# A windowed transformer on eight cores: warm-up matmuls, the handover from attention to the layers, query transfers, weight splits, and the banks of the last mixes

## The chip, the cores and the metric

The kernel runs on the eight NeuronCores of one Trainium2 chip. Each core takes 2 of the 16 sequences and works alone. The time is that of the slowest core, in microseconds of device time. TensorE (PE) multiplies, VectorE (DVE), ScalarE (ACT) and GpSimd (POOL) work element by element, and SyncE (SP) issues most of the transfers. Each engine runs its own instructions in order and waits on semaphores for the others.

## The reference

An input of 16 sequences of 256 tokens by 128 numbers passes three residual parts. The first two are attention with 16 heads of 8, one causal, one causal plus a second attention over 64 context tokens. The third is a stack of six layers, and most of the time is spent there:

```python
def attn_layer(x, Wqkv, qs, ksc, Wo):
    q, k, v = heads(x @ Wqkv)            # 16 heads of 64
    q = l2norm(q) * qs
    k = l2norm(k) * ksc
    q = q * cos * scale + rotate_half(q) * sin * scale
    k = k * cos * inv + rotate_half(k) * sin * inv
    out = local_attention(q, k, v)       # windows of 32 tokens: own and previous
    return out @ Wo

def ffn_layer(x, g, bln, W1, b1, W2, b2):
    xn = layernorm(x) * g + bln
    a, gate = jnp.split(xn @ W1 + b1, 2, -1)
    return a * jax.nn.gelu(gate, approximate=False) @ W2 + b2

for i in range(6):
    x = attn_layer(shift_tokens(x), ...) + x
    x = ffn_layer(shift_tokens(x), ...) + x
```

## The kernel before, in words

`attention_blocks` does the first two parts in 40 **units**. A unit is two heads of one sequence; units 36 to 39 are the last, cross-attention ones. For each unit TensorE forms scores (`scores`), VectorE takes maxima (`highest`), ScalarE exponentials, TensorE transposes the probabilities (`turn`) and every second unit multiplies them with the values (`mix`). Units and other steps take two pairs of PSUM banks in turn (`slot_of`); the table `behind` says which step follows which unit. The weights of layer 0 are prepared here too.

`transformer_layers` does the six layers. An **item** is one layer of one sequence, 12 in all, numbered 0 to 11. The passage numbered `it` in the loops holds the attention of item `it`, the FFN of item `it - 1` and the projections of item `it + 1`; I call that passage "item `it`" below. The first FFN step is the mean (L1981), so its matmul marks the start of a passage. Passage 12 has the last FFN alone.

The projections of an item are eight steps `m`, keys and queries in turn, for four groups of four heads. Each is six matmuls (`project`, with a weight split into a high and a low part), a square on ScalarE (`square`), the sum of its two halves on GpSimd (`add_halves`), two multiplies with the rotary tables on VectorE (`scale`), their sum on GpSimd (`rotate`), the sum of squares on TensorE (`sum_squares`), the inverse norm on ScalarE (`invert_norms`), and the product of both on VectorE (`lay`). Keys then go by a transfer of SP into `k_pairs`, queries by two transfers that ScalarE issues (`pair_queries`) into `q_pairs`. A `lay` of group `j` waits until the transfers of group `j - 2` have landed.

In even passages the next layer's weights are rounded on ScalarE (`round_weights`) and the rest is made on GpSimd (`split_weights`). In odd ones GpSimd makes the tables (`make_tables`) and VectorE copies the FFN weights. The values are mixed into `p_score` (`mix`, eight steps in four pairs), ScalarE and VectorE copy each pair out, and 16 products add up the output (`attend`).

The order of everything is written out by hand, engine by engine; a wait on a semaphore stands ahead of each instruction that needs it.

## Time and profile before

| | us |
|---|---|
| median of 3 runs | 637.2 |
| lowest, highest | 634.0, 677.63 |
| the profiled execution | 634.36 |
| its span on core 6, the slowest | 632.5 |
| spans of the eight cores | 623.5 to 632.5 |
| TensorE busy, core 6 | 584.2 (92%) |
| VectorE busy | 448.6 (71%) |
| ScalarE busy | 372.4 (59%) |
| GpSimd busy | 329.8 (52%) |

A busy share is a mean over stages with different limits. The difference of span and time, 1.86 us, lies outside the recorded instructions. The granted clock is TensorE's as a share of 2.4 GHz; 0.5 is 1.2 GHz.

### The profile page before, as it was taken

To read this page: it belongs to the slowest core of one execution; us is meant where nothing else is said; L and a number is where in the kernel's file an instruction comes from. 1 tells how busy PE (TensorE), PEld (TensorE's weight loads), DVE (VectorE), ACT (ScalarE), POOL (GpSimd) and SP (SyncE) were. 2 spreads that over 40 slices of the span, in tenths; PEclk is the share of its full clock that TensorE was granted. 3 is DMA by queue.
4 is the path that set the end of the run, shared out by engine and by line. 5 is a ranking of instruction groups with operands and counts; after the bars stand their busy time and mean duration, and the time that the engine had idled before them with its cause. 6 is when DMAs were issued, how large, how long until landed. Compare 5 with 4: busy or idle time off the path is not lost. (4 is left out here: it accounts for less than half of the span.)

```text
span 632.5 us, 14625 instructions; the slowest of 8 cores (623.5 to 632.5 us)
## 1 busy us (share of the span) xinstructions
PE 584.2 (92%) x5470; PEld 461.1 (73%) x5470; DVE 448.6 (71%) x904; ACT 372.4 (59%) x730; POOL 329.8 (52%) x314
## 2 busy tenths in 40 slices
PE   8998998978999998979989999899998999999875
PEld 6666675666778787867868788687887878778653
DVE  4577755739895786867869678686786868868622
ACT  3576766636663746637557574666847657475512
POOL 2360000009594772957937777287763977549300
PEclk9799999998899999979999999999999999999997
DMA  8300000015222045130261303513045230402200
GB/s 204 101 3 1 2 2 1 1 36 194 79 67 68 2 114 193 50 85 2 68 238 33 103 1 96 211 42 94 1 117 190 51 86 15 119 3 68 67 1 17
DMA packets 33061, 44.65 MB, mean 71 GB/s; under 512 B 5344, under 2 KB 31968, under 8 KB 32224
## 3 DMA queue, kind: packets, MB, share of 16 engines
q1 hardware_dynamic: 19168, 31.13, 17.4%
q10 hardware_dynamic: 13824, 12.59, 6.0%
q8 instruction: 44, 0.72, 0.5%
q14 instruction: 25, 0.20, 0.1%
HBM read 18.27 MB, written 0.26 MB: 29 GB/s over the span
## 5 line engine op out<-in xcount | busy, mean ns | idle before, releaser
L1164 POOL TENSOR_TENSOR f_sqs<-f_sq 128x256 f32<-128x256 f32 x96 | 78.5, 823 | 150.1 <-ACT f_sq L1288 148.8
L1174 POOL TENSOR_TENSOR f_rot<-f_up,f_vp 128x512 f32<-128x512 f32 x96 | 130.4, 1369 | 19.1 <-DVE f_laid_k L1521 18.7
L1884 PE MATMUL f_plast<-t_y_t,t_w_vo 128*128 128x256 f32 x384 | 90.4, 380 | 0.8 <-ACT t_y_t L1336 0.8
L1181 POOL TENSOR_TENSOR f_prob<-f_prob,f_rden 128x512 f32<-128x512 f32 x48 | 52.5, 1096 | 69.7 <-DVE f_rden L1543 69.7
L1510 DVE TENSOR_TENSOR f_up<-f_pqk,t_straight 128x512 f32<-128x512 f32 x96 | 65.6, 684 | 28.1 <-ACT f_sq L1288 15.3
L1884 PEld LDWEIGHTS f_plast<-t_y_t,t_w_vo 128*128 128x128 f32 x384 | 72.7, 190 | 11.2 <-ACT t_y_t L1336 1.4
L1288 ACT ACTIVATE f_sq<-f_pqk 128x512 f32<-128x512 f32 x96 | 57.1, 596 | 40.0 <-PE f_pqk L1741 36.3
L1739 PE MATMUL f_pqk<-f_xs_hi,t_wqk_hi 128*128 128x256 f32 x192 | 64.4, 336 | 1.1 <-DVE f_vp L1511 1.0
L1511 DVE TENSOR_TENSOR f_vp<-f_pqk,t_crossed 128x512 f32<-128x512 f32 x96 | 65.1, 678 | 0.0
L1783 PE MATMUL f_plast<-f_sqs,t_head_ones 128*128 128x256 f32 x192 | 58.3, 396 | 2.1 <-POOL f_sqs L1164 2.0
L1322 ACT ACTIVATE f_prob<-f_pscore 128x512 f32<-128x512 f32 x48 | 28.8, 599 | 48.0 <-PE f_pscore L1837 47.8
L1866 PE MATMUL f_pscore<-f_prob_t,t_xw 64*128 64x256 f32 x384 | 54.4, 401 | 2.7 <-DVE t_y_t L1550 2.7
L515 ACT ACTIVATE a_prob<-a_ps,a_negmax 128x128 f32<-128x128 f32 (+1 forms) x128 | 47.1, 427 | 16.3 <-DVE a_negmax L669 10.9
L1740 PE MATMUL f_pqk<-f_xs_lo,t_wqk_hi 128*128 128x256 f32 x192 | 54.6, 284 | 0.0
L1521 DVE SCALAR_TENSOR_TENSOR f_laid_k<-f_rn,f_rot 128x512 f32<-128x512 f32 x48 | 42.6, 888 | 16.8 <-ACT f_rn L1300 9.5
L1741 PE MATMUL f_pqk<-f_xs_hi,t_wqk_lo 128*128 128x256 f32 x192 | 54.5, 284 | 0.0
L1828 PE MATMUL f_pscore<-t_k_pairs,t_q_pairs 128*32 128x128 f32 x1536 | 52.1, 279 | 0.0
L1532 DVE TENSOR_REDUCE f_negmax<-f_pscore 128x8 fp32r<-128x512 f32 x48 | 33.1, 689 | 23.8 <-PE f_pscore L1828 23.4
L1866 PEld LDWEIGHTS f_pscore<-f_prob_t,t_xw 64*128 64x128 f32 x384 | 34.0, 186 | 16.1 <-issue 8.0
L1739 PEld LDWEIGHTS f_pqk<-f_xs_hi,t_wqk_hi 128*128 128x128 f32 x192 | 36.5, 190 | 11.7 <-DVE f_vp L1511 7.3
L1828 PEld LDWEIGHTS f_pscore<-t_k_pairs,t_q_pairs 128*32 128x32 f32 x1536 | 43.9, 114 | 0.8
L1538 DVE TENSOR_REDUCE f_den<-f_prob 128x8 f32<-128x512 f32 x48 | 32.5, 678 | 12.7 <-ACT f_prob L1322 12.5
(199 smaller groups left out, 1249.7 us busy)
## 6 DMA issues: line engine op xcount, KB each, us to landing
t_raw<-w_layers SPq DMA_DIRECT2D x6, 2632.0 KB, 11.1
t_k_pairs<-f_laid_k SPq DMA_DIRECT2D x192, 64.0 KB, 2.1
t_q_pairs<-f_laid_q ACTq DMA_DIRECT2D x96, 128.0 KB, 2.2
a_w<-w_attn SPq DMA_DIRECT2D x1, 576.0 KB, 5.1
t_trig<-consts SPq DMA_DIRECT2D x1, 512.0 KB, 6.4
a_x<-x SPq DMA_DIRECT2D x2, 128.0 KB, 3.2
out<-stream SPq DMA_DIRECT2D x1, 256.0 KB, 2.3
a_w<-w_attn SPq DMA_DIRECT2D x1, 196.0 KB, 4.2
```

Source lines behind the costliest of these rows:

```text
L1164: nc.gpsimd.tensor_tensor(out=sqs[:, m % 2], in0=sq[:, m % 2, 0], in1=sq[:, m % 2, 1], op=ALU.add)\
L1174: nc.gpsimd.tensor_tensor(out=rot[:, k % 3], in0=up[:, m % 2], in1=vp[:, m % 2, ::-1, :], op=ALU.add).then_inc(rotated, 1)
L1288: nc.scalar.activation(sq[:, m % 2].rearrange("p a n -> p (a n)"), p_qk[:, m % 2, :], ACT.Square)\
L1510: nc.vector.tensor_tensor(out=up[:, m % 2], in0=src, in1=straight[:, slot, t], op=ALU.mult)
L1511: nc.vector.tensor_tensor(out=vp[:, m % 2], in0=src, in1=crossed[:, slot, t], op=ALU.mult).then_inc(scaled, 1)
L1739: nc.tensor.matmul(out, hi, xs_hi[:], start=True, stop=False)
L1740: nc.tensor.matmul(out, hi, xs_lo[:], start=False, stop=False)
L1741: last = nc.tensor.matmul(out, lo, xs_hi[:], start=False, stop=True)
L1783: nc.tensor.matmul(p_norm[:, t * T:(t + 1) * T], head_ones[:], sqs[:, m % 2, :], start=True, stop=True)\
L1828: last = nc.tensor.matmul(p_score[32 * c:32 * c + 32, j % 2, to].rearrange("p (h k) -> p h k", h=2), q_pairs[:, j, pair, at:at + WINDOW], ...
L1866: last = nc.tensor.matmul(out.rearrange("p (j a n) -> p j a n", j=QUADS, a=2), xw[keys, it % 2, w if odd else w + 2, :], prob_t[keys, :, 2 ...
L1884: last = nc.tensor.matmul(p_att, w_vo[:, layer_of(it) % 2, head, :], y_t[:, head, :], start=(head == 0), stop=(head == HEADS - 1))
```

## The change

Five things change.

**Opening.** Instead of 20 warm-up matmuls ahead of everything there are 9, then 3, 6 and 3 at later places. Two of ScalarE's three casts go ahead of the keys, into other places, and the second sequence's norm goes behind two query copies on VectorE.

**First projections in the attention part.** The PSUM banks and the tiles of the projections are now shared by both parts. The last two units carry the first two steps `m` of item 0, with square, halves, scaling and rotation, and the matmuls of the third. The bias sums and the copies of the FFN weights go to the end of the attention part. The layers' opening begins with step 2 and its order on all engines is new.

**Query transfers.** The second group's `pair_queries` goes ahead of the last windows' copy, and the third group's ahead of half the rounding.

**Weight splits.** The rounding is made in two halves with the last inverse norms between them; the splits wait until all eight `lay` of the item are done; the tables stand behind all four `normalise`.

**Last mixes.** In item 11 odd pairs of mixes go to `p_turn`, and a pair waits for the copies of the pair before the last. Passage 12 gets 2, 2, 3 and 2 extra matmuls between its steps.

New helpers, and the counts of the extra matmuls:

```diff
 VEC = 16
-WARM = 20
+WARM_MEAN, WARM_SQUARES, WARM_HIDDEN, WARM_OUT = 2, 2, 3, 2
+WARM_FIRST, WARM_SECOND, WARM_THIRD, WARM_FOURTH = 9, 3, 6, 3
 
...
+def multiply_inputs(nc, t, slot, m):
+
+    for ab in range(2):
+        at_w = ((m % 2 * QUADS + m // 2) * 2 + ab) * P
+        hi, lo = t.wqk_hi[:, slot, at_w:at_w + P], t.wqk_lo[:, slot, at_w:at_w + P]
+        out = t.banks[m % 2][:, 1, ab * T:(ab + 1) * T]
+        nc.tensor.matmul(out, hi, t.xs_hi, start=True, stop=False)
+        nc.tensor.matmul(out, hi, t.xs_lo, start=False, stop=False)
+        last = nc.tensor.matmul(out, lo, t.xs_hi, start=False, stop=True)
+    last.then_inc(t.projected, 1)
+
+
+def square_projection(nc, t, m):
+    nc.scalar.activation(t.sq[:, m % 2].rearrange("p a n -> p (a n)"), t.banks[m % 2][:, 1, :], ACT.Square)\
+        .then_inc(t.squared, 1)
+
+
+def scale_projection(nc, t, slot, m):
+    src = t.banks[m % 2][:, 1, :].rearrange("p (a n) -> p a n", a=2)
+    nc.vector.tensor_tensor(out=t.up[:, m % 2], in0=src, in1=t.straight[:, slot, m % 2], op=ALU.mult)
+    nc.vector.tensor_tensor(out=t.vp[:, m % 2], in0=src, in1=t.crossed[:, slot, m % 2], op=ALU.mult).then_inc(t.scaled, 1)
+
+
+def add_square_halves(nc, t, m):
+    nc.gpsimd.tensor_tensor(out=t.sqs[:, m % 2], in0=t.sq[:, m % 2, 0], in1=t.sq[:, m % 2, 1], op=ALU.add)\
+        .then_inc(t.halves_sum, 1)
+
+
+def rotate_projection(nc, t, k):
+    nc.gpsimd.tensor_tensor(out=t.rot[:, k % 3], in0=t.up[:, k % 2], in1=t.vp[:, k % 2, ::-1, :], op=ALU.add)\
+        .then_inc(t.rotated, 1)
```

The attention part on GpSimd and ScalarE:

```diff
+
+            for m in range(2):
+                pool.wait_ge(t_layer.squared, m + 1)
+                add_square_halves(nc, t_layer, m)
+                pool.wait_ge(t_layer.scaled, m + 1)
+                rotate_projection(nc, t_layer, m)
...
             take_roots(0)
+            act.wait_ge(ident_in, 16)
+            nc.scalar.copy(ident_b[:], ident[:]).then_inc(consts_set, 1)
             take_tokens(0)
+            nc.scalar.copy(ident_r[:], ident[:]).then_inc(consts_set, 1)
             take_roots(1)
+            act.wait_ge(causal_in, 16)
+            nc.scalar.copy(causal[:], causal32).then_inc(consts_set, 1)
             act.wait_ge(w_first_in, 16)
             take_keys(0)
             take_values(0)
-            act.wait_ge(ident_in, 16)
-            act.wait_ge(causal_in, 16)
-            nc.scalar.copy(causal[:], causal32[:]).then_inc(consts_set, 1)
-            nc.scalar.copy(ident_b[:], ident[:]).then_inc(consts_set, 1)
-            nc.scalar.copy(ident_r[:], ident[:]).then_inc(consts_set, 1)
-
-            for u in range(UNITS):
...
+            def round_first():
+
+                act.wait_ge(t_layer.shifted_in, 1)
+                nc.scalar.copy(t_layer.xs_hi, t_layer.xs[:, 0, FRONT:FRONT + T]).then_inc(t_layer.hi_split, 1)
+
+            def square_first(m):
+                act.wait_ge(t_layer.projected, m + 1)
+                square_projection(nc, t_layer, m)
+
+            for u in range(UNITS - 1):
                 if u in TOKENS_AT:
                     take_tokens(TOKENS_AT[u])
+                if u == UNITS - 3:
+                    round_first()
+                if u == UNITS - 2:
+                    square_first(0)
...
+            square_first(1)
+            act.wait_ge(turned, 2 * (UNITS - 2))
+            act.wait_ge(shifted, crosses_before(UNITS))
+            nc.scalar.activation(prob[:, 1].rearrange("p a b -> p (a b)")[:, 0:512], slot_of("unit", UNITS - 1)[:, 0, :],
+                                 ACT.Exp).then_inc(exped, 2)
```

The same on VectorE and TensorE:

```diff
+                if u == UNITS - 3:
+                    dve.wait_ge(h_set, 5)
+                    shift_tokens(nc, t_layer.xs[:, 0, FRONT:FRONT + T], t_layer.x[:, 0, :]).then_inc(t_layer.shifted_in, 1)
+                if u >= UNITS - 2:
+                    scale_first(u - UNITS + 2)
+
+            dve.wait_ge(t_layer.w_in, 16)
+            take_ffn_weights(nc, t_layer, 0)
             copy_outputs(3)
-            dve.wait_ge(h_set, 5)
-            shift_tokens(nc, t_layer.xs[:, 0, FRONT:FRONT + T], t_layer.x[:, 0, :]).then_inc(t_layer.shifted_in, 1)
+            take_ffn_bias(nc, dve, t_layer, 0, slot_of("bias", 0)[:, 0, :])
...
+            def keep_warm(count):
+                for _ in range(count):
+                    nc.tensor.matmul(p_out[:, 0, 0:P], ones, ones, start=True, stop=True)
+
             pe.wait_ge(ones_made, 1)
-            for n in range(WARM):
-                nc.tensor.matmul(p_out[:, 0, 0:P], ones, ones, start=True, stop=True)
+            keep_warm(WARM_FIRST)
             pe.wait_ge(ident_in, 16)
             turn_tokens(0)
+            keep_warm(WARM_SECOND)
             pe.wait_ge(w_first_in, 16)
             project(0)
+            keep_warm(WARM_THIRD)
             pe.wait_ge(consts_set, 3)
-            for u in range(UNITS):
+            def project_first(m):
+
+                pe.wait_ge(exped, 2 * (UNITS - 4))
+                pe.wait_ge(t_layer.lo_made, 2)
+                pe.wait_ge(t_layer.lo_split, 1)
+                multiply_inputs(nc, t_layer, 0, m)
+
+            for u in range(UNITS - 1):
                 scores(u)
+                if u == UNITS - 2:
+                    project_first(0)
                 stage(u)
                 if u >= 3 and u % 2:
                     mix(u - 3)
+                if u == 1:
+                    keep_warm(WARM_FOURTH)
...
+            scores(UNITS - 1)
+            project_first(1)
+            turn(UNITS - 2)
+            shift(UNITS - 1)
+            mix(UNITS - 4)
+            turn(UNITS - 1)
+            pe.wait_ge(t_layer.scaled, 1)
+            project_first(2)
             mix(UNITS - 2)
+            free_slot("bias", 0)
+            sum_bias(nc, t_layer, slot_of("bias", 0)[:, 0, :])
```

The layers: banks of the last mixes, and the order on GpSimd and ScalarE (the loop over passages):

```diff
-            return p_score[:, w % 2, :].rearrange("p (w h n) -> p h w n", w=2, n=WINDOW)
+        def mix_bank(it, v, odd):
+
+            return p_turn[:, odd, :] if it == ITEMS - 1 and v % 2 else p_score[odd]
+
+        def mix_from(it, w):
+            return mix_bank(it, w // 2, w % 2).rearrange("p (w h n) -> p h w n", w=2, n=WINDOW)
...
-                pool.wait_ge(hi_made, layer + 1)
+                pool.wait_ge(hi_made, 2 * layer + half + 1)
                 if layer >= 2:
                     pool.wait_ge(projected, PROJ * SEQS * (layer - 1))
                 split_weights(nc, tiles, layer, half)
...
                 for u in range(QUADS):
                     normalise(it, u)
-                    if prepares_ffn(it) and u % 2:
-                        make_next_tables(layer_of(n), u // 2)
+                if prepares_ffn(it):
+                    for queries in range(2):
+                        make_next_tables(layer_of(n), queries)
...
                 if prepares(it):
+
+                    pool.wait_ge(laid, PROJ * (n + 1))
                     for half in range(2):
                         split_next_weights(layer_of(it) + 1, half)
...
                     pair_queries(n, 0)
                     square(n, 6)
+                    pair_queries(n, 1)
                     copy_windows(n, 2)
                     square(n, 7)
                     invert_norms(n, 2)
-                    pair_queries(n, 1)
+                if prepares(it):
+                    round_next_weights(layer_of(it) + 1, 0)
+                if makes:
                     invert_norms(n, 3)
+                    pair_queries(n, 2)
                 if prepares(it):
-                    round_next_weights(layer_of(it) + 1)
+                    round_next_weights(layer_of(it) + 1, 1)
                 if makes:
-                    pair_queries(n, 2)
                     pair_queries(n, 3)
```

The layers: a piece of VectorE's opening, the waits of a mix, and an extra matmul:

```diff
+            norm_last()
             scale(0, 6)
+            lay(0, 4)
             scale(0, 7)
-            norm_last()
-            lay(0, 4)
             lay(0, 5)
+            highest(0, 0)
             shift_last()
             lay(0, 6)
             lay(0, 7)
-            highest(0, 0)
             split_inputs(1)
             highest(0, 1)
...
             def mix(it, v):
 
-                if v:
-                    pe.wait_ge(mixed_a, PAIRS_OF_WINDOWS * it + v)
-                    pe.wait_ge(mixed_v, PAIRS_OF_WINDOWS * it + v)
+                mixes_copied = v - 1 if it == ITEMS - 1 else v
+                if mixes_copied > 0:
+                    pe.wait_ge(mixed_a, PAIRS_OF_WINDOWS * it + mixes_copied)
+                    pe.wait_ge(mixed_v, PAIRS_OF_WINDOWS * it + mixes_copied)
                 for w in (2 * v, 2 * v + 1):
                     for odd in range(2):
                         keys = slice(64 * odd, 64 * odd + 64)
                         at = WINDOW * (w % 4)
-                        out = p_score[:, odd, 8 * WINDOW * (w % 2):8 * WINDOW * (w % 2 + 1)]
+                        out = mix_bank(it, v, odd)[:, 8 * WINDOW * (w % 2):8 * WINDOW * (w % 2 + 1)]
                         last = nc.tensor.matmul(out.rearrange("p (j a n) -> p j a n", j=QUADS, a=2),
                                                 xw[keys, it % 2, w if odd else w + 2, :],
                                                 prob_t[keys, :, 2 * (w // 4):2 * (w // 4) + 2, at:at + WINDOW],
...
+            def keep_warm(count):
+
+                for _ in range(count):
+                    nc.tensor.matmul(p_norm[:, 0:T], ident[:], x[:, 0, :], start=True, stop=True)
...
                     scores(it, 1)
+                if not attends:
+                    keep_warm(WARM_MEAN)
```

How the order moves is seen best in the built programs. A line number is that of the kernel it belongs to. TensorE at the start, before (L964 is a warm-up, L769 turns tokens, L778 to L781 project, L824 opens the first scores):

```order
L964 MATMUL a_ps<-t_y_t 128x128 x20
L769 MATMUL a_ps<-t_ident,t_y_t 128x128 x2
L778 MATMUL a_ps<-a_h_t,a_w 128x256
L779 MATMUL a_ps<-a_h_t,a_w 128x256
L781 MATMUL a_ps<-a_w,a_h_t 128x128 x2
L824 MATMUL a_ps<-a_causal,t_ident_b 128x2x128 x2
L828 MATMUL a_ps<-t_straight,t_w_vo 128x128 x2
```

and now (L1064 is the warm-up, L869 turns, L878 to L881 project, L924 opens the scores):

```order
L1064 MATMUL t_ps<-t_y_t 128x128 x9
L869 MATMUL t_ps<-t_ident,t_y_t 128x128 x2
L1064 MATMUL t_ps<-t_y_t 128x128 x3
L878 MATMUL t_ps<-t_attn_in,t_w_attn 128x256
L879 MATMUL t_ps<-t_attn_in,t_w_attn 128x256
L881 MATMUL t_ps<-t_w_attn,t_attn_in 128x128 x2
L1064 MATMUL t_ps<-t_y_t 128x128 x6
L924 MATMUL t_ps<-a_causal,t_ident_b 128x2x128 x2
L928 MATMUL t_ps<-t_straight,t_w_vo 128x128 x2
```

The 20 became 9, 3 and 6, and the last six stand between the projection and the scores.

TensorE from the transposes of unit 36 (L850), before; L242 are the bias sums, L813 and L838 scores and shift of a cross unit, L884 a mix:

```order
L850 MATMUL a_ps<-t_ident,a_prob 128x128 x4
L838 MATMUL a_ps<-a_negmax,t_ident_r 128x512
L242 MATMUL a_ps<-t_raw 128x1 x6
L813 MATMUL a_ps<-a_kc_tiles,t_xw 128x256 x2
L850 MATMUL a_ps<-t_ident,a_prob 128x128 x4
L838 MATMUL a_ps<-a_negmax,t_ident_r 128x512
L813 MATMUL a_ps<-a_kc_tiles,t_xw 128x256 x2
L884 MATMUL a_ps<-a_prob_t,a_vc_a 32x128 x16
```

and now, L950, L938 and L913 being the same steps, L272 to L274 a projection:

```order
L950 MATMUL t_ps<-t_ident,a_prob 128x128 x4
L938 MATMUL t_ps<-a_negmax,t_ident_r 128x512
L913 MATMUL t_ps<-a_kc_tiles,t_xw 128x256 x2
L272 MATMUL t_ps<-t_xs_hi,t_wqk_hi 128x256
L273 MATMUL t_ps<-t_xs_lo,t_wqk_hi 128x256
L274 MATMUL t_ps<-t_xs_hi,t_wqk_lo 128x256
L272 MATMUL t_ps<-t_xs_hi,t_wqk_hi 128x256
L273 MATMUL t_ps<-t_xs_lo,t_wqk_hi 128x256
L274 MATMUL t_ps<-t_xs_hi,t_wqk_lo 128x256
L950 MATMUL t_ps<-t_ident,a_prob 128x128 x4
L938 MATMUL t_ps<-a_negmax,t_ident_r 128x512
L913 MATMUL t_ps<-a_kc_tiles,t_xw 128x256 x2
```

The bias sums are gone from between the two units, and projections follow the scores of units 38 and 39.

ScalarE at the end of an even passage, before (L1288 square, L1313 window copy, L1298 and L1300 inverse norms, L1280 query transfers, L199 rounding):

```order
L1280 DMA t_q_pairs<-f_laid_q 64x2x256 x2
L1288 ACTIVATE f_sq<-f_pqk 128x512
L1313 COPY t_xw<-f_pturn 128x256
L1288 ACTIVATE f_sq<-f_pqk 128x512
L1298 ACTIVATE f_rn<-f_plast 128x512
L1300 ACTIVATE f_rn<-f_rn 128x512
L1280 DMA t_q_pairs<-f_laid_q 64x2x256 x2
L1298 ACTIVATE f_rn<-f_plast 128x512
L1300 ACTIVATE f_rn<-f_rn 128x512
L199 CAST t_wqk_hi<-t_raw 128x2048
L1280 DMA t_q_pairs<-f_laid_q 64x2x256 x4
```

and now (L279, L1429, L1414 and L1416, L1397, L217):

```order
L279 ACTIVATE t_w_attn<-t_ps 128x512
L1397 DMA t_q_pairs<-f_laid_q 64x2x256 x2
L1429 COPY t_xw<-t_ps 128x256
L279 ACTIVATE t_w_attn<-t_ps 128x512
L1414 ACTIVATE f_rn<-t_ps 128x512
L1416 ACTIVATE f_rn<-f_rn 128x512
L217 CAST t_wqk_hi<-t_raw 128x1024
L1414 ACTIVATE f_rn<-t_ps 128x512
L1416 ACTIVATE f_rn<-f_rn 128x512
L1397 DMA t_q_pairs<-f_laid_q 64x2x256 x2
L217 CAST t_wqk_hi<-t_raw 128x1024
L1397 DMA t_q_pairs<-f_laid_q 64x2x256 x2
```

The second pair of transfers moved ahead of the window copy and a square, and the rounding is in two parts.

## Rows read from the trace of the kernel before

**Rows 1.** The cores: span and mean granted clock.
```profile
core 1: 627.8 us, clock 0.975
...
core 5: 625.7 us, clock 0.986
...
core 6: 632.5 us, clock 0.970
```

**Rows 2.** Timeline of core 6, opening (start us, us, engine, line, out<-in).
```profile
0.98 7.66 PE L964 MATMUL a_ps<-t_y_t 128*128 128x128 f32 x40 [0.98 <-POOL t_y_t L420]
...
4.38 0.60 DVE L586 TENSOR_SCALAR t_y_t<-a_x,t_y_t 128x128 f32<-128x128 f32 x2 [0.67 <-ACT t_y_t L456]
...
12.07 0.31 ACT L531 CAST t_ident_r<-t_ident 128x128 fp32r<-128x128 f32 x1
```

**Rows 3.** Stretches of core 6: busy us by engine, clock, DMA share.
```profile
15.00:20.00 5.00, 4.54 (x22) 2.65 (x18) 1.71 (x5) 2.85 (x9) 0.00 (x0) 0.50 0.97 303
```

**Rows 4.** The same stretch of core 5.
```profile
15.00:20.00 5.00, 4.51 (x38) 3.37 (x36) 3.56 (x10) 3.58 (x11) 0.00 (x0) 1.00 0.91 307
```

**Rows 5.** Timeline of core 5: last cast, first row of the layers.
```profile
10.55 0.31 ACT L531 CAST t_ident_r<-t_ident 128x128 fp32r<-128x128 f32 x1
...
133.53 1.47 PE L1749 MATMUL f_pturn<-t_ident,t_y_t 128*128 128x128 f32 x6 [1.84 <-DVE f_eps L1493]
```

**Rows 6.** Timeline of core 6, end of attention and start of the layers.
```profile
127.10 1.40 PE L242 MATMUL a_ps<-t_raw 128*128 128x1 f32 x12
...
135.81 1.08 PE L884 MATMUL a_ps<-a_prob_t,a_vc_a 128*32 128x128 f32 x32 [0.68 <-ACT a_prob_t L508]
...
138.73 1.09 PE L1749 MATMUL f_pturn<-t_ident,t_y_t 128*128 128x128 f32 x8 [1.84 <-DVE f_eps L1493]
```

**Rows 7.** Opening of the layers on core 6 as one stretch.
```profile
138.70:160.50 21.80, 17.75 (x92) 14.35 (x92) 19.29 (x35) 12.23 (x24) 16.29 (x16) 0.77 0.52 173
```

**Rows 8.** Scaling's multiply (group of the page), and a timeline row of core 6.
```profile
L1510 DVE TENSOR_TENSOR f_up<-f_pqk,t_straight 128x512 f32<-128x512 f32 x96 | 65.6, 684 | 28.1 <-ACT f_sq L1288 15.3
...
164.88 0.28 PE L1739 MATMUL f_pqk<-f_xs_hi,t_wqk_hi 128*128 128x256 f32 x1
```

**Rows 9.** Timeline of core 6: lays and weight splits, items 2 and 4.
```profile
273.58 0.69 DVE L1521 SCALAR_TENSOR_TENSOR f_laid_k<-f_rn,f_rot 128x512 f32<-128x512 f32 x1 [2.70 <-DMA t_q_pairs<-f_laid_q]
...
274.19 2.84 DVE L1521 SCALAR_TENSOR_TENSOR f_laid_q<-f_rn,f_rot 128x512 f32<-128x512 f32 x1
...
273.89 5.35 POOL L205 TENSOR_TENSOR t_wqk_lo<-t_raw,t_wqk_hi 128x1024 fp32r<-128x1024 f32 x2 [1.89 <-ACT t_wqk_hi L199]
...
356.56 4.70 POOL L205 TENSOR_TENSOR t_wqk_lo<-t_raw,t_wqk_hi 128x1024 fp32r<-128x1024 f32 x2 [1.89 <-ACT t_wqk_hi L199]
```

**Rows 10.** Items 2 to 5 of core 6 as stretches.
```profile
236.50:277.90 41.40, 36.49 (x360) 29.98 (x356) 30.67 (x53) 25.16 (x43) 25.42 (x22) 0.99 0.41 122
...
277.90:319.20 41.30, 40.48 (x369) 32.83 (x369) 31.15 (x57) 23.46 (x42) 28.45 (x29) 0.93 0.16 44
...
319.20:357.40 38.20, 36.42 (x361) 30.10 (x357) 28.91 (x53) 25.17 (x43) 22.25 (x21) 1.00 0.40 129
...
357.40:396.00 38.60, 37.88 (x373) 30.98 (x369) 30.11 (x57) 23.57 (x42) 30.88 (x30) 1.00 0.21 56
```

**Rows 11.** Timeline of core 6, items 10 to 12 and the tail.
```profile
593.94 1.13 PE L1896 MATMUL f_plast<-t_y_t,t_w 128*128 128x256 f32 x4
...
602.70 1.13 PE L1866 MATMUL f_pscore<-f_prob_t,t_xw 64*128 64x256 f32 x8 [0.91 <-DVE t_y_t L1550]
...
604.71 1.13 PE L1866 MATMUL f_pscore<-f_prob_t,t_xw 64*128 64x256 f32 x8 [0.88 <-DVE t_y_t L1550]
...
608.50 7.17 PE L1884 MATMUL f_plast<-t_y_t,t_w_vo 128*128 128x256 f32 x32 [0.64 <-ACT t_y_t L1336]
...
618.28 1.22 PE L1992 MATMUL f_pqk<-t_y_t,t_mean_w 128*128 128x256 f32 x2 [0.96 <-ACT t_y_t L1429]
...
620.98 2.07 PE L1896 MATMUL f_plast<-t_y_t,t_w 128*128 128x256 f32 x4 [1.47 <-DVE t_y_t L1669]
```

250 lines of the change are left out of this document (125 added, 125 removed).

## The prediction

> **What bounds the kernel now.** Read the cores first, because the time is that of the slowest one. Core 6 sets it with a span of 632.5 us at a mean granted clock of 0.970; core 5 has 625.7 at 0.986 and core 1 627.8 [rows 1]. The chain that ended last reaches back only a few us, so I go by stage. In the steady items TensorE is the bound: 37.88 us busy of 38.60 and 36.42 of 38.20 [rows 10]. An edit there gains next to nothing, unless it removes an event. Outside the steady items TensorE waits: in the opening, where attention hands over to the layers, and in the last item. That is where the rest of the change lies.
>
> **Opening.** TensorE's 20 warm-up matmuls run from 0.98 to 8.64, while the normed tokens that it must turn next are written at 4.98 (4.38 and 0.60); the last of three casts that the first scores wait for ends at 12.38 [rows 2]. Now 9 warm-ups come first. At 7.66/20 = 0.38 us each they end near 4.4, so turning starts at about 5.1. The casts of the identity move into ScalarE's idle time. The second sequence's roots now stand ahead of the keys on ScalarE, and its norm stands behind the first query copy on VectorE. I put the first scores at about 9.1 if everything runs at full clock: 3.3 us earlier. But 6 warm-ups stand right ahead of them, and with fewer before them more of this runs at 1.2 GHz: 12 passes at 0.19 are 2.3 us behind a projection that ends near 7.9, so scores at 10.2. Between 2.2 and 3.3 I take **2.5**; the bounds are 1 and 3.3, the low one for a projection at the low clock.
>
> **Clock in the opening.** On core 6 the granted clock is 0.50 from 15 to 20 us, after a stretch in which TensorE waited for the casts [rows 3]. On core 5 it stays 1.00 [rows 4]. Core 5's last cast starts at 10.55 against 12.07 and its layers at 133.53 against 138.73 [rows 2, 5, 6]. So 5.20 - 1.52 = 3.7 us is what the low stretch costs. The added matmuls (3 after turning, 6 after the projection, 3 after unit 1) fill the waits. The slowest of eight cores counts, and the gaps between 3.9 and 5.1 and before the turn of unit 0 stay open, so I take **2.0** of 3.7. Bounds 0 and 3.7.
>
> **End of attention.** The bias sums leave their place between units 37 and 38, where they hold TensorE 1.40 us, and go behind the last mix [rows 6]. In come three projections (six matmuls each, about 0.7 us), two squarings of about 0.6 on ScalarE, two scalings of 1.3 and the first split on VectorE, two additions and two rotations on GpSimd. VectorE and ScalarE idle over 1 us per cross unit here and take them. New waits: ScalarE's rounding waits for VectorE's shift, and the transposed copy of unit 36 is queued behind it (0.2 us late); VectorE's scaling waits for the square, and the maximum of unit 39 is queued behind it. Followed unit by unit the last mix ends about 1.2 us before today's 136.89, the bias sums then add 1.4, and today's shift at the end (0.6) is gone. I take **0.8** of gain; bounds -1 (a maximum behind a late scaling) and +1.5.
>
> **Opening of the layers.** From 138.7 to 160.5 VectorE is busy 19.29 of 21.80 us, TensorE 17.75 at a clock of 0.77 [rows 7]: VectorE leads. Its queue loses two scalings of two multiplies, 4 x 0.68 = 2.7 [rows 8], and the split, about 0.4, so 3.1 us. GpSimd loses about 4 us. The first projection of the second sequence starts at 164.88 [rows 8], 26.2 us after the block's start. It waits for the last sequence's norm, shift and split, which now stand earlier. Adding up the new queue to that split gives 21.3 us, so up to 4.9 earlier. Query transfers issue from ScalarE at about 0.6 us each and one now stands ahead of square 6. I take **4.2**; bounds 2.6 and 5.5.
>
> **Query transfers and weight splits.** In item 2 VectorE waits 2.70 us for a query transfer. Then the last lay takes 2.84 instead of 0.69, because GpSimd's weight split started 0.30 before it [rows 9]. The item takes 41.40 instead of 38.20, and the next 41.30 instead of 38.60 with its clock at 0.93 [rows 10]. Together that is 5.9. The change issues this transfer behind the fourth lay, some 3 us earlier and beside a wait of ScalarE. It also makes the split wait for the eighth lay, which rules this collision out. I take **5.4** on core 6; bounds 2.2 (the lay alone) and 5.9. Core 1 has no such event, and there it gains 0. In the quiet item 4 the split starts at 356.56, when the last lay is over by 0.5 us [rows 9], so the new wait costs nothing; half of the rounding is done before the last norms. The tables behind all four normalisations free the third one 0.6 us sooner, where TensorE is not waiting. I take 0 for both; bounds +1.6 and -1.6 us over four items.
>
> **Last item.** Three mixes wait some 0.9 us each for the copies before them and start 2.01 us apart; the output products start at 608.50 [rows 11]. With two pairs of banks a mix waits for the copies of the mix before the last. The matmuls (about 1.0) and the copies (0.7) then overlap: four mixes end about 604.8, the last copy 605.5. Gain **3.0**; bounds 2 and 3.2.
>
> **Tail.** Then the clock is low: the variance takes 1.22 us, and the hidden products 2.07 for four passes, where at full clock four take 1.13 [rows 11]. Keeping it up returns 0.5 at the variance. Twelve hidden passes at 0.23 take 2.8 instead of 4.8, but behind them ScalarE's three functions become the next wait, so 1.9 comes through. The two matmuls ahead of the output products cost up to 0.9, of which I count 0.5. Sum **1.9**; bounds -0.9 (the clock falls anyway) and 2.7.
>
> **Sum.** 2.5 + 2.0 + 0.8 + 4.2 + 5.4 + 3.0 + 1.9 = 19.8. The profiled execution took 634.36, of which 1.9 lies outside the span, so 614.6. Core 1 has no event in item 2, so 14.4 of gain, and 627.8 + 1.9 - 14.4 = 615.3 if its last item, low in clock like the others' tail, gives nothing more. Both ends meet: **614.5 us**. The runs shown have 634.0 as the lowest and 637.2 as the median, and the profiled one is at the low end.
>
> **A rule against the change.** When GpSimd's split ran beside a lay, the lay took four times as long [rows 9]. The Trainium skill (GPSIMD Engine Reference, architecture table and Key points) says that GpSimd shares its SBUF interfaces with VectorE, and that VectorE's instructions with two SBUF inputs or in a two-port mode suffer. The trace agrees for the lay, 2.84 against 0.69. By that rule the splits and tables are only moved onto the next item's VectorE work: the product of the normalised input has two SBUF inputs, the copies of the next FFN weights none in PSUM. By the row the sum stays 614.5; by the rule it would be up to 2.15 for each of nine items more, 634.
>
> **Rivals.**
> (1) **The clock is not held.** The added matmuls leave gaps, the opening runs low for as long as before and the tail falls too: 614.6 + 2.0 + 1.9 + 1.5 of the opening = 620. For it: eight cores must all hold. Against: core 5 holds already.
> (2) **The query transfer is late anyway**, from the weights' own load, and TensorE idles long enough to lose its clock: 614.6 + 5.4 = 620. For it: the wait is on every core. Against: some 3 us of room.
> (3) **The held work collides with the next item.** This one ends slower. The split waits for the last lay and blocks GpSimd in the next item's first normalisation. One half split is 4.70/2 = 2.35 us, and a wait of that size can cost the clock, 2.7 as in item 3: 5.05 in each of four items, 20.2, so 634.8; with the tables at 2.15 in five items 645. It decides from a split that starts later than 356.5 in item 4, that is, a last lay 0.5 us later than now.
> (4) **The gains at the handover are given back**: VectorE's queue is only reordered, later waits take it up and 4.2 + 0.8 go. 619.6, and with (1) 625.
> (5) **All at the good bound**: 3.3 + 3.7 + 1.5 + 5.5 + 5.9 + 3.2 + 2.7 = 25.8, so 608.6.
>
> **How the numbers follow.** Forecast (611 to 618) 0.55; (5) 0.10; (1) 0.15; (2) 0.08; (4) 0.08, half of it with (1); (3) 0.04. The range 607 to 623 takes in all but (3) and the worse half of (4). A measurement of this kernel tells about 2% from no change, and 2% under 637.2 is 624.4, but under 634.0 it is 621.3, so part of (1), (2) and (4) counts as no change: faster 0.86, within 2% 0.11, slower 0.03.
>
> **What would show it.** First scores near 10; granted clock of 1.00 from 15 to 25 on all cores; the layers' first instruction at 131 to 134; item 2 at 38.2 to 38.6 with no lay over 1.5; mixes of the last item about 1 us apart; variance matmul of about 0.7. The forecast is wrong if an item from 2 to 10 takes over 39.5, or if a low clock is back before 30 us on the slowest core.

## The result and the profile after

The changed kernel takes **611.5 us** (median of 4 runs, 610.7 to 613.8) against 637.2 of the kernel before (634.0, 637.2 and 643.3). Some executions of several of these kernels took 2 to 14% longer, with one die's cores at a lower clock (a fourth one of the kernel before took 677.6, which puts its median over all four at 640.3); they are left out of every time given here. The ratio of the runs is 0.959, 95% interval 0.949 to 0.968: faster by about 4%. The forecast was 614.5 with a range of 607 to 623. The kernel before varies more from run to run than the changed one, so I compare the two profiled executions, 634.36 and 611.57 us, stage by stage.

The cores come first. Their spans now lie between 606.5 and 609.8, where they lay between 623.5 and 632.5. The slowest is core 7; core 6, the slowest before [rows 1], is now the fastest.

```profile
core 6: 606.5 us, clock 0.994
core 7: 609.8 us, clock 0.993
```

In the opening of core 7 (a timeline, answering to [rows 2]) the warm-ups end at 4.78, and the first scores start at 9.95 instead of 12.43.

```profile
0.98 3.80 PE L1064 MATMUL t_ps<-t_y_t 128*128 128x128 f32 x18 [0.98 <-POOL t_y_t L477]
...
7.70 1.50 PE L1064 MATMUL t_ps<-t_y_t 128*128 128x128 f32 x12
9.95 0.38 PE L924 MATMUL t_ps<-a_causal,t_ident_b 128*128 128x256 bf16 x2 [0.75 <-DVE t_w_vo L677]
```

The stretch in which core 6 had a clock of 0.50 [rows 3] is now at 1.00, on core 7 as on the seven others. It looks like core 5 of the kernel before [rows 4].

```profile
15.00:20.00 5.00, 4.51 (x46) 3.03 (x42) 3.97 (x12) 2.93 (x9) 0.33 (x1) 1.00 0.96 300
```

The layers' first instruction is at 131.43 (before 138.73, [rows 6]). In the opening that follows [rows 7] TensorE waits 2.68, 0.95, 1.30 and 1.43 us on core 7:

```profile
131.43 1.09 PE L1855 MATMUL t_ps<-t_ident,t_y_t 128*128 128x128 f32 x8 [0.79 <-DVE f_eps L1610]
...
145.99 0.40 PE L1927 MATMUL t_ps<-t_mask,t_ident_b 128*32 128x256 bf16 x8 [2.68 <-DMA t_q_pairs<-f_laid_q]
...
149.50 0.48 PE L1944 MATMUL t_ps<-f_negmax,t_ident_r 128*128 128x512 f32 x1 [0.95 <-DVE f_negmax L1647]
...
152.49 0.36 PE L272 MATMUL t_ps<-t_xs_hi,t_wqk_hi 128*128 128x256 f32 x1 [1.30 <-issue]
...
155.07 0.62 PE L1927 MATMUL t_ps<-t_mask,t_ident_b 128*32 128x256 bf16 x8 [1.43 <-DMA t_q_pairs<-f_laid_q]
155.48 1.92 PE L1935 MATMUL t_ps<-t_k_pairs,t_q_pairs 128*32 128x128 f32 x32
```

The same 10 us as a stretch, on core 7 and on core 6 (columns as in [rows 3]): behind the waits the clock of core 7 falls to 0.67, so that 32 score matmuls take 1.92 instead of 1.05 us.

```profile
151.00:161.00 10.00, 7.28 (x101) 5.47 (x93) 5.65 (x11) 4.33 (x7) 4.70 (x5) 0.67 0.27 79
```
```profile
151.00:161.00 10.00, 9.17 (x143) 7.63 (x136) 8.15 (x17) 6.18 (x10) 5.67 (x6) 0.91 0.28 81
```

Items 2 to 5 as stretches, answering to [rows 10]: all take 38.20 with a clock of 1.00. The 41.40 and 41.30 are gone, and the 38.60 as well.

```profile
227.60:265.80 38.20, 36.43 (x361) 30.11 (x357) 28.93 (x53) 25.36 (x44) 22.65 (x21) 1.00 0.39 127
265.80:304.00 38.20, 37.84 (x373) 31.09 (x369) 30.30 (x57) 23.49 (x42) 30.66 (x30) 1.00 0.21 57
304.00:342.20 38.20, 36.42 (x361) 30.10 (x357) 28.92 (x53) 25.37 (x44) 22.68 (x21) 1.00 0.39 126
342.20:380.40 38.20, 37.84 (x371) 31.09 (x369) 30.35 (x57) 23.49 (x42) 30.62 (x30) 1.00 0.19 53
```

At the end of item 2 (VectorE's lays are L1636, GpSimd's split L224, its normalisation L1299; compare [rows 9]) no lay waits for a transfer or is stretched. The split starts 0.07 us behind the last lay. The next normalisation could start when VectorE's reciprocal (L1658) is done, at 268.34, but it starts at 269.22, as the split ends, and TensorE's transposes (L1959) wait 0.31 for it.

```profile
263.19 0.69 DVE L1636 SCALAR_TENSOR_TENSOR f_laid_k<-f_rn,t_attn_in 128x512 f32<-128x512 f32 x1 [1.24 <-POOL t_attn_in L295]
...
263.80 0.69 DVE L1636 SCALAR_TENSOR_TENSOR f_laid_q<-f_rn,t_attn_in 128x512 f32<-128x512 f32 x1
...
264.56 4.70 POOL L224 TENSOR_TENSOR t_wqk_lo<-t_raw,t_wqk_hi 128x1024 fp32r<-128x1024 f32 x2 [1.48 <-DVE f_laid_q L1636]
...
268.14 0.20 DVE L1658 RECIPROCAL f_rden<-f_den 128x8 f32<-128x8 f32 x1
...
269.22 1.05 POOL L1299 TENSOR_TENSOR f_prob<-f_prob,f_rden 128x512 f32<-128x512 f32 x1
...
270.32 0.66 PE L1959 MATMUL t_ps<-t_ident,f_prob 128*128 128x128 f32 x4 [0.31 <-POOL f_prob L1299]
```

Item 1 has no split ahead of it. There the normalisation follows the reciprocal at once and TensorE does not wait:

```profile
192.46 1.04 POOL L1299 TENSOR_TENSOR f_prob<-f_prob,f_rden 128x512 f32<-128x512 f32 x1 [6.76 <-DVE f_rden L1658]
...
193.96 0.63 PE L1959 MATMUL t_ps<-t_ident,f_prob 128*128 128x128 f32 x4
```

Item 1 takes 37.8 us, and items 3, 5, 7 and 9, which all have this wait of 0.3, take 38.2.

The last mixes (L1974) and the tail, answering to [rows 11]: 32 passes of the four mixes run together in 4.04 us, where they started 2.0 us apart; the variance (L2107) takes 0.70 instead of 1.22, and twelve hidden passes (L2004) 2.86.

```profile
583.17 4.04 PE L1974 MATMUL t_ps<-f_prob_t,t_xw 64*128 64x256 f32 x32
...
597.64 0.70 PE L2107 MATMUL t_ps<-t_y_t,t_mean_w 128*128 128x256 f32 x2
...
599.81 2.86 PE L2004 MATMUL t_ps<-t_y_t,t_w 128*128 128x256 f32 x12 [0.18 <-DVE t_y_t L1781]
```

From such rows the time of each stage follows, as the difference of the starts of its first instruction and of the next stage's. A passage starts with its mean matmul (L1981 before, L2094 now).

| stage | core 6 before | core 7 after | gain | mean gain of 8 cores | my term |
|---|---|---|---|---|---|
| start to first scores | 12.4 | 9.9 | 2.5 | 1.8 | 2.5 |
| to the layers' first instruction | 126.3 | 121.5 | 4.8 | 4.1 | 2.0 + 0.8 |
| to the first mean | 59.1 | 58.4 | 0.8 | 3.0 | 4.2 |
| items 1 to 9 | 352.3 | 343.4 | 8.8 | 5.1 | 5.4 + 0 |
| item 10 | 37.9 | 37.3 | 0.5 | 0.1 | 0 |
| item 11 (last mixes, output) | 28.6 | 25.5 | 3.2 | 4.3 | 3.0 |
| last mean to TensorE's end | 12.4 | 10.3 | 2.1 | 1.5 | 1.9 |
| sum | 629.0 | 606.3 | 22.7 | 19.9 | 19.8 |

The gains are differences of the unrounded times, and the mean gain is the difference of the means of all eight cores. Item 11 took 31.6 instead of 28.6 on cores 1, 3 and 4 before.

### The profile page after: what moved, and what is told of

It is laid out like the page before. It is cut to its first block and busy times, and to the rows that moved or that the text cites. A ratio compares the mean times of both kernels' runs of the same rounds, so it can differ in the third digit from the quotient of the medians.

```text
span 609.8 us, 14676 instructions; the slowest of 8 cores (606.5 to 609.8 us)
## 1 busy us (share of the span) xinstructions
PE 572.6 (94%) x5490; PEld 455.9 (75%) x5490; DVE 445.9 (73%) x904; ACT 372.7 (61%) x735; POOL 330.6 (54%) x314
## 5 line engine op out<-in xcount | busy, mean ns | idle before, releaser
L290 POOL TENSOR_TENSOR t_w_attn<-t_w_attn 128x256 f32<-128x256 f32 x96 | 79.1, 827 | 127.3 <-ACT t_w_attn L279 120.9
L295 POOL TENSOR_TENSOR t_attn_in<-t_v_attn 128x512 f32<-128x512 f32 x96 | 130.5, 1369 | 23.2 <-DVE f_laid_k L1636 12.1
L1299 POOL TENSOR_TENSOR f_prob<-f_prob,f_rden 128x512 f32<-128x512 f32 x48 | 52.5, 1095 | 78.0 <-DVE f_rden L1658 78.0
L1992 PE MATMUL t_ps<-t_y_t,t_w_vo 128*128 128x256 f32 x384 | 90.4, 380 | 0.8 <-ACT t_y_t L1452 0.6
L285 DVE TENSOR_TENSOR t_v_attn<-t_ps,t_straight 128x512 f32<-128x512 f32 x96 | 65.7, 684 | 30.5 <-ACT t_w_attn L279 17.1
L1992 PEld LDWEIGHTS t_ps<-t_y_t,t_w_vo 128*128 128x128 f32 x384 | 72.7, 190 | 11.2 <-ACT t_y_t L1452 1.4
L279 ACT ACTIVATE t_w_attn<-t_ps 128x512 f32<-128x512 f32 x96 | 57.1, 596 | 37.0 <-PE t_ps L274 33.8
L272 PE MATMUL t_ps<-t_xs_hi,t_wqk_hi 128*128 128x256 f32 x192 | 64.6, 336 | 2.0 <-issue 1.3
L286 DVE TENSOR_TENSOR t_v_attn<-t_ps,t_crossed 128x512 f32<-128x512 f32 x96 | 65.1, 678 | 0.0
L1890 PE MATMUL t_ps<-t_w_attn,t_head_ones 128*128 128x256 f32 x192 | 56.7, 386 | 0.0
L273 PE MATMUL t_ps<-t_xs_lo,t_wqk_hi 128*128 128x256 f32 x192 | 54.2, 282 | 0.0
L274 PE MATMUL t_ps<-t_xs_hi,t_wqk_lo 128*128 128x256 f32 x192 | 54.1, 282 | 0.0
L1438 ACT ACTIVATE f_prob<-t_ps 128x512 f32<-128x512 f32 x48 | 28.8, 601 | 41.3 <-PE t_ps L1944 39.4
L1974 PE MATMUL t_ps<-f_prob_t,t_xw 64*128 64x256 f32 x384 | 53.9, 400 | 0.0
L1636 DVE SCALAR_TENSOR_TENSOR f_laid_k<-f_rn,t_attn_in 128x512 f32<-128x512 f32 x48 | 42.2, 878 | 14.8 <-issue 8.9
L272 PEld LDWEIGHTS t_ps<-t_xs_hi,t_wqk_hi 128*128 128x128 f32 x192 | 36.3, 189 | 12.5 <-DVE t_v_attn L286 6.4
L1974 PEld LDWEIGHTS t_ps<-f_prob_t,t_xw 64*128 64x128 f32 x384 | 34.0, 186 | 13.0 <-issue 8.0
```

The source lines that it names most:

```text
L272: nc.tensor.matmul(out, hi, t.xs_hi, start=True, stop=False)
L273: nc.tensor.matmul(out, hi, t.xs_lo, start=False, stop=False)
L274: last = nc.tensor.matmul(out, lo, t.xs_hi, start=False, stop=True)
L279: nc.scalar.activation(t.sq[:, m % 2].rearrange("p a n -> p (a n)"), t.banks[m % 2][:, 1, :], ACT.Square)\
L285: nc.vector.tensor_tensor(out=t.up[:, m % 2], in0=src, in1=t.straight[:, slot, m % 2], op=ALU.mult)
L286: nc.vector.tensor_tensor(out=t.vp[:, m % 2], in0=src, in1=t.crossed[:, slot, m % 2], op=ALU.mult).then_inc(t.scaled, 1)
```

## Experiments

All are edits of the changed kernel, but for one, and each but `query_back`, which has two, has three or more timed runs. 611.5 is the time to compare with. The changed kernel's four runs spread over 3 us, so differences of less than 1 us in the time are not resolved. Lengths of stages and statements on single cores are from one profiled execution of each kernel.

### The matmuls between the steps of the opening

```diff
-WARM_FIRST, WARM_SECOND, WARM_THIRD, WARM_FOURTH = 9, 3, 6, 3
+WARM_FIRST, WARM_SECOND, WARM_THIRD, WARM_FOURTH = 20, 0, 0, 0    # old_warm
+WARM_FIRST, WARM_SECOND, WARM_THIRD, WARM_FOURTH = 9, 0, 0, 0     # no_fill
```

> 

> The changed kernel with 20 warm-up matmuls ahead of everything and none of the 3, 6 and 3 that stand later. Theory A: the matmuls between turning, projection and scores hold the clock. First scores 2.2 us later (about 12.1) and the clock at 0.5 from about 15 to 23 us, worth 3.6: 611.4 + 5.8 = 617.2. Rival B: the clock fell because TensorE waited for the casts of the identity, which now stand elsewhere, so it stays at 1.00 without the fills: 611.4 + 2.2 = 613.6.

> 

> The changed kernel with the 9 warm-ups ahead of everything, and none of the 3, 6 and 3 that stand later. Theory A: the first scores start at about 9.9 as in the changed kernel or a little earlier, and the clock falls between 10 and 25 us on most cores: 611.4 + 3.6 = 615. Rival B: with the casts' wait gone the clock holds: 611.0 to 611.5.

Measured: 617.0 us (615.3 to 617.9) and 616.3 (615.1 to 616.6), so 5.5 and 4.8 more than the changed kernel. Without the fills the first scores start at 9.3 to 9.9 us on six cores (9.5 to 10.4 on seven of the changed kernel's), so nothing is lost by time, but the part up to the layers takes 123.8 to 125.9 us instead of 121.5 on seven of eight cores. The stretch from 15 to 20 us shows why, here core 1 of each (first the kernel without fills, then the one with 20 warm-ups):

```profile
15.00:20.00 5.00, 5.00 (x22) 3.61 (x21) 1.89 (x6) 2.92 (x8) 0.00 (x0) 0.50 0.97 305
```
```profile
15.00:20.00 5.00, 4.54 (x22) 2.65 (x18) 1.71 (x5) 2.28 (x7) 0.00 (x0) 0.50 0.96 291
```

Rival B falls in both: the casts stand elsewhere in these kernels and the clock falls all the same. With 20 warm-ups the first scores start at 10.7 to 11.9, and the clock falls there on three cores of eight. It is the matmuls between the steps that hold it on all of them. But rival B is not wholly wrong: in the kernel before, with the same 20 warm-ups, the clock from 15 to 20 us was 0.50 to 0.52 on seven cores (all but core 5), so the earlier casts and the moved norm seem to have kept it on four of them.

### The handover

The kernel before with all parts of the change except the projections in the attention part and the new order of the layers' opening. Against the changed kernel that is, on TensorE (the other engines follow suit):

```diff
                 scores(u)
-                if u == UNITS - 2:
-                    project_first(0)
...
-            project_first(1)
...
-            project_first(2)
             mix(UNITS - 2)
-            free_slot("bias", 0)
-            sum_bias(nc, t_layer, slot_of("bias", 0)[:, 0, :])
...
             turn_last_outputs()
+            project(0, 0)
+            project(0, 1)
```

> 

> The kernel before, with every part of the change except the first projections in the attention part and the new order of the layers' opening (so the opening, query transfers, rounding, splits, tables, last mixes and the extra matmuls of the last passage are those of the changed kernel). Theory A (my terms): the handover is worth 0.8 at the end of attention and 4.2 in the layers' opening, so 611.4 + 5.0 = 616.4. Theory B (reading of the two traces): 1.2 at the end of attention, and on the slowest core only 0.8 in the layers' opening, so about 613.5. Rival C: the gain of a handover is taken back later altogether: 611.5.

Measured: 615.6 us (615.1 to 617.0), 4.1 more. From the first scores to the layers' first instruction it takes 122.6 us on all cores instead of 121.5: 1.1 of the 4.1. The layers' opening takes 58.7 to 60.5 us, in the mean 59.2, against 55.0 to 58.4 and 56.2 in the mean. So the handover is worth 3.0 a core there. The 4.1 of the time agrees with the sum of these two. It lies between the 5.0 of my terms and the 2.1 that one profile's slowest cores gave: the core that decides is another in the next execution.

### What spreads the layers' opening

TensorE's waits in the opening are for the query transfers, while the load of layer 1's 2632 KB is under way, and for VectorE. The early load brings 4096 of 5264 columns of it during attention; the fills stand in the waits.

```diff
+            sp.wait_ge(t_layer.lo_made, 2)
+            sp.wait_ge(t_layer.vo_sum, 2)
+            sp.dma_start(t_layer.raw[:, 0:W_1[0]], w_layers[1][:, 0:W_1[0]]).then_inc(t_layer.w_early, 16)
...
             sum_squares(0, 7)
+            keep_warm(4, p_ffn_bank)
             shift(0, 0)
             pe.wait_ge(last_y_set, 1)
             scores(0, 1)
+            keep_warm(2, p_ffn_bank)
             project(1, 0)
             shift(0, 1)
+            keep_warm(2, p_ffn_bank)
             scores(0, 2)
```

> 

> The changed kernel, but 4096 of the 5264 columns of layer 1's weights are loaded during the attention part (as soon as GpSimd's splits and TensorE's weight products have read layer 0's), and only the rest at the start of the layers. Theory A: from the layers' first instruction to the first mean takes 55.0 to 55.8 us on five cores of the changed kernel but 57.0 to 58.4 on cores 0, 5 and 7, because there the load of 2632 KB lies over the transfers of item 0's queries and keys and the clock falls in the waits. Without the load in the way all eight cores take 55.0 to 55.8, the slowest span goes from 609.8 to about 607, the time from 611.4 to about 608.5. Rival B: the waits come from VectorE's queue, and the load has nothing to do with it: time 611.4 +- 1, cores still 3 us apart. Rival C: the earlier load disturbs attention: its 121.5 us grow.

> 

> The changed kernel with 8 more extra matmuls (about 0.46 us each at full clock) in the layers' opening, where TensorE waits longest: 4 ahead of the first shift (its wait is 0.95 to 2.86 us on the cores seen), 2 ahead of the second sequence's first projection, 2 ahead of the third scores. Theory A: what makes the opening of the layers 57 to 58.4 us on some cores in place of 55 is the clock that falls in these waits (0.50 from about 151 to 161 on core 6 of the early-load kernel, whose load was out of the way). With the waits filled all cores take 54.5 to 55.8 and the time is 608.5 +- 1. Rival B: the extra matmuls stand on the path (the waits differ from core to core) and cost as much as they bring: 611.4 +- 1. Rival C: VectorE's queue alone sets the opening: no change in the pattern, 611 to 612.

> 

> The extra matmuls of the layers' opening and the early load of layer 1's weights together. Theory A (clock) and the early load's own small effect: first transfer of queries not waited for, wait for the first maximum 2.8 us on all cores and filled: opening of the layers 54.4 to 55.5 on all cores, time 607.5 to 609. Rival: as without the fills, 611.3, one core in eight at 58.

Measured: 611.3, 611.1 and 611.8 us. None is faster than the changed kernel, so theory A was wrong about the time in all three. The stages say more. The opening of the layers, lowest, mean and highest of eight cores:

| kernel | lowest | mean | highest |
|---|---|---|---|
| before | 58.9 | 59.2 | 60.1 |
| changed | 55.0 | 56.2 | 58.4 |
| early load | 54.4 | 55.9 | 58.1 |
| fills | 55.2 | 56.3 | 57.6 |
| both | 54.6 | 55.5 | 56.7 |

The early load does take the wait for the first query transfer away, on all eight cores. But then TensorE waits 2.84 us for VectorE's maximum (L1655), and the clock falls behind that. The rows are a timeline of TensorE, and stretches, both of core 6 with the early load:

```profile
149.57 0.48 PE L1952 MATMUL t_ps<-f_negmax,t_ident_r 128*128 128x512 f32 x1 [2.84 <-DVE f_negmax L1655]
```
```profile
145.00:150.00 5.00, 1.78 (x10) 0.71 (x11) 5.00 (x10) 1.65 (x4) 3.99 (x3) 1.00 0.47 119
150.00:155.00 5.00, 3.86 (x52) 2.88 (x55) 3.67 (x9) 1.77 (x4) 0.13 (x2) 0.57 0.51 138
155.00:160.00 5.00, 5.00 (x74) 3.96 (x70) 2.69 (x5) 2.79 (x4) 4.02 (x5) 0.50 0.11 37
```

VectorE is busy for all 5.00 us there, so this wait is set by VectorE's queue, and no load. The same stretches of all cores give the clock: between 140 and 165 us it falls on seven cores of the changed kernel, on all eight with the early load, on three with the fills, and on none with both. One core with both, core 0:

```profile
145.00:150.00 5.00, 3.67 (x26) 2.47 (x29) 4.99 (x10) 1.59 (x4) 4.03 (x3) 1.00 0.45 117
150.00:155.00 5.00, 4.33 (x67) 3.29 (x59) 4.38 (x9) 2.80 (x5) 1.12 (x2) 1.00 0.55 161
```

So theory A is right about the clock and wrong about what it is worth: with both edits the mean of the stage is 0.7 us shorter, not 3, and 0.4 of that comes with the early load alone. That VectorE's queue sets the rest, and that the extra matmuls take their own time, is likely and was not tested. In the profiled execution with both edits the slowest core had another event: in item 2 core 1 waited 1.54 us for a key transfer, and the item took 39.8 us instead of 38.2. That hides part of the gain; whether the edits brought this wait about is open. Over nine kernels with the changed opening, 72 cores, the stage took 54.5 to 58.7 us with a median of 55.9. The slowest of eight such draws lies near the upper end, whatever is done for one of them.

### Query transfers and the wait ahead of the weight splits

`query_back` puts the query transfers of groups 1 and 2 back, `split_free` takes the wait away, and `both_back` does both.

```diff
                 if prepares(it):
-                    pool.wait_ge(laid, PROJ * (n + 1))          # split_free, both_back
                     for half in range(2):
                         split_next_weights(layer_of(it) + 1, half)
...
-                    pair_queries(n, 1)                          # query_back, both_back
                     copy_windows(n, 2)
                     square(n, 7)
                     invert_norms(n, 2)
+                    pair_queries(n, 1)
...
                     invert_norms(n, 3)
-                    pair_queries(n, 2)
                 if prepares(it):
                     round_next_weights(layer_of(it) + 1, 1)
                 if makes:
+                    pair_queries(n, 2)
                     pair_queries(n, 3)
```

> 

> The changed kernel with the query transfers of groups 1 and 2 at their old places (group 1 behind the norms of group 2, group 2 behind the whole rounding). Theory A (my prediction): the late transfer makes VectorE wait 1.8 to 2.7 us in item 2, but the long item needs the weight split beside the last lay as well, which the wait on the eighth lay still rules out: item 2 stays at 38.2 to 39 us, time 611.4 to 612.5. Rival B: the wait alone costs the item and the clock: 41.4 and 41.2 in items 2 and 3, time 611.4 + 5.9 = 617.

> 

> The changed kernel without GpSimd's wait for the eighth lay ahead of the weight splits. Half of the rounding is done before the last norms, so the first split can start before the last two lays (in item 2 of the changed kernel it waited 1.48 us for the last one). Theory A: the last lay is stretched from 0.69 to about 2.8 us in items 2, 4, 6 and 8, and each of these items takes up to 2.2 us more: up to 611.4 + 8.6 = 620. Rival B: only the pair of late transfer and early split makes the long item; with the transfer early there is slack and the items stay at 38.2: 611.4.

> 

> The changed kernel with the old places of the query transfers and without the wait for the eighth lay: only the two halves of the rounding are left of this part of the change. Theory A: item 2 is long again on most cores (41.4, and 41.2 behind it by the clock), as on cores 2, 5 and 6 of the kernel before: 611.4 + 5.9 = 617.3, more if the earlier half of the rounding brings the collision into items 4, 6 and 8 as well (up to 2.2 each). Rival B: the sum of what query_back and split_free cost alone, no more.

Measured, with the length of items in the profiled execution, lowest and highest of eight cores:

| kernel | us | item 2 | 3 | 4 | 5 | 6 | 8 |
|---|---|---|---|---|---|---|---|
| before | 637.2 | 38.4 to 41.4 | 38.8 to 41.4 | 38.2 | 38.6 to 38.8 | 38.2 to 38.7 | 38.2 to 38.4 |
| changed | 611.5 | 38.2 | 38.2 | 38.2 | 38.2 | 38.2 to 38.3 | 38.2 to 38.5 |
| query_back | 618.5, 619.0 | 38.5 to 39.3 | 39.3 to 39.7 | 39.2 to 41.8 | 38.5 to 38.8 | 38.2 to 38.4 | 38.2 to 40.6 |
| split_free | 635.0 | 42.0 to 43.9 | 39.4 to 40.6 | 42.0 to 42.1 | 39.4 to 41.1 | 42.1 to 42.2 | 42.0 to 42.4 |
| both_back | 639.1 | 42.0 to 42.7 | 39.8 to 42.3 | 42.2 to 44.2 | 39.3 to 40.6 | 42.1 to 44.5 | 42.0 to 42.2 |

The wait is by far the larger part. Without it the changed kernel is no faster than the kernel before (ratio 0.999, 0.996 to 1.003; `both_back` 1.004, 1.002 to 1.007). In `split_free` both last lays of items 2, 4, 6 and 8 take 2.8 us on all eight cores. This is the end of item 4 on core 0, the slowest: the split (L224) starts right behind GpSimd's last rotation and lies over both last lays (L1634), 2.78 and 2.82 us instead of 0.69, and TensorE waits 3.80 us for VectorE's shifted input ahead of the next mean (L2092).

```profile
345.71 5.12 POOL L224 TENSOR_TENSOR t_wqk_lo<-t_raw,t_wqk_hi 128x1024 fp32r<-128x1024 f32 x2
345.85 2.78 DVE L1634 SCALAR_TENSOR_TENSOR f_laid_k<-f_rn,t_attn_in 128x512 f32<-128x512 f32 x1 [1.24 <-POOL t_attn_in L295]
...
348.55 2.82 DVE L1634 SCALAR_TENSOR_TENSOR f_laid_q<-f_rn,t_attn_in 128x512 f32<-128x512 f32 x1
...
352.29 1.19 PE L2092 MATMUL t_ps<-f_xs,t_mean_w 128*128 128x256 f32 x2 [3.80 <-DVE f_xs L1764]
```

The stretches of items 4 and 5 show the second payment, a clock of 0.93 in the item behind:

```profile
310.20:352.30 42.10, 36.51 (x365) 30.12 (x357) 32.83 (x53) 25.34 (x44) 26.47 (x22) 0.98 0.39 120
352.30:392.50 40.20, 40.14 (x369) 32.77 (x369) 30.82 (x57) 23.36 (x42) 27.22 (x28) 0.93 0.16 46
```

Over items 2 to 9 of core 0 this adds up: four times 3.8 to 3.9, and 2.3, 2.0, 1.8 and 1.3 in the items behind, 22.9 of the 23.5 us. The kernel before did not have this in every even item. Its rounding came as a whole behind the last norms, and in item 4 its split started when the last lay was over by 0.5 us [rows 9]. `both_back` has the old transfers and no wait, as that kernel had, and only the rounding in halves, and it has the long items all the same. So with the rounding in halves the wait is necessary. What the halves and the wait earn on top of the earlier transfers is not shown, because no run has the whole rounding with the earlier transfers. The traces show one thing for them: the split now ends 3.5 us into the next item (269.26 against 265.76) where it ended 3.9 us into it before (356.56 + 4.70 in [rows 9], against 357.35), and TensorE's wait for the first normalisation there is 0.31 instead of 0.71 us.

The transfers alone cost 7.0 and 7.5 us when they go back, not the 0 to 1.1 of theory A, and the long item is the fourth, not the second as in rival B. No lay is stretched there. Late in item 4 the lay waits 3.21 us for a transfer (core 7), and TensorE is busy 5.57 us of the last 6.90. The larger part of the item's 3.6 extra us is the clock: it is 0.73 in the first 4.9 us of the item, and TensorE is busy 38.45 us in the item instead of 36.42. So a late transfer costs an item without the split beside a lay. The wait on the eighth lay then holds the split until 347.08, and the first normalisation of item 5 (which starts at 347.92) until 351.73; its transpose (L1959) waits for that.

```profile
345.71 0.69 DVE L1636 SCALAR_TENSOR_TENSOR f_laid_k<-f_rn,t_attn_in 128x512 f32<-128x512 f32 x1 [3.21 <-DMA t_q_pairs<-f_laid_q]
...
346.32 0.68 DVE L1636 SCALAR_TENSOR_TENSOR f_laid_q<-f_rn,t_attn_in 128x512 f32<-128x512 f32 x1
...
347.08 4.68 POOL L224 TENSOR_TENSOR t_wqk_lo<-t_raw,t_wqk_hi 128x1024 fp32r<-128x1024 f32 x2 [3.45 <-DVE f_laid_q L1636]
...
351.73 1.04 POOL L1299 TENSOR_TENSOR f_prob<-f_prob,f_rden 128x512 f32<-128x512 f32 x1
...
352.82 0.66 PE L1959 MATMUL t_ps<-t_ident,f_prob 128*128 128x128 f32 x4 [0.45 <-POOL f_prob L1299]
```

So this kernel has what my third rival described, held work of GpSimd in the next item's first normalisation. It costs TensorE 0.45 us there. The changed kernel has it as well, with 0.31 in items 3, 5, 7 and 9 (shown above), and so had the kernel before, with 0.71 in item 5 of core 6:

```profile
362.31 0.66 PE L1852 MATMUL f_pturn<-t_ident,f_prob 128*128 128x128 f32 x4 [0.71 <-POOL f_prob L1181]
```

### The tables

```diff
                 for u in range(QUADS):
                     normalise(it, u)
-                if prepares_ffn(it):
-                    for queries in range(2):
-                        make_next_tables(layer_of(n), queries)
+                    if prepares_ffn(it) and u % 2:
+                        make_next_tables(layer_of(n), u // 2)
```

> 

> The changed kernel with the tables made between the second and third normalisation and behind the fourth again. My term was 0. The two traces say otherwise: items 3, 5, 7 and 9 took 38.6 before and 38.2 now on every core, item 1 38.6 and 37.8, so Theory A: 0.8 + 4 x 0.4 = 2.4 us come back, 611.4 + 2.4 = 613.8. Rival B (my term): these items were shortened by the other moves on ScalarE, and the tables change nothing: 611.4 +- 0.5, items stay at 38.2.

Measured: 615.4 us (613.3 to 617.8), 3.9 more, where theory A has 2.4. The items are as theory A has them, 38.6 to 38.7 for items 1, 3, 5, 7 and 9 and still 38.2 for items 2, 4 and 6, except that item 1 takes 40.1 to 40.3 on three cores, which it does not foresee. In item 1 the tables stand between the second and the third normalisation (GpSimd's timeline, core 2), and TensorE's transpose waits for the third:

```profile
196.12 1.27 POOL L1299 TENSOR_TENSOR f_prob<-f_prob,f_rden 128x512 f32<-128x512 f32 x1 [1.59 <-DVE f_rden L1657]
197.37 0.92 POOL L234 TENSOR_SCALAR t_straight<-t_trig,t_raw 128x256 f32<-128x256 f32 x1
...
199.63 0.47 POOL L235 TENSOR_SCALAR t_crossed<-t_trig,t_raw 128x256 f32<-128x256 f32 x1
200.07 2.04 POOL L1299 TENSOR_TENSOR f_prob<-f_prob,f_rden 128x512 f32<-128x512 f32 x2
```
```profile
201.16 0.66 PE L1958 MATMUL t_ps<-t_ident,f_prob 128*128 128x128 f32 x4 [0.69 <-POOL f_prob L1299]
```

In item 3 of the same core TensorE waits 0.31 us for the first normalisation, as without this edit, and 0.27 for the third:

```profile
278.00 0.66 PE L1958 MATMUL t_ps<-t_ident,f_prob 128*128 128x128 f32 x4 [0.27 <-POOL f_prob L1299]
```

In item 5 of the kernel before (core 6) the 0.71 for the first normalisation was TensorE's only such wait. So in items 3, 5, 7 and 9 the split that ends 0.4 us earlier brings nothing while the tables are in their old place: the third normalisation's wait takes it back. What the tables bring there with the old split was not run.

### The last mixes and the tail

```diff
-            return p_turn[:, odd, :] if it == ITEMS - 1 and v % 2 else p_score[odd]     # one_pair
+            return p_score[odd]
...
-                mixes_copied = v - 1 if it == ITEMS - 1 else v
+                mixes_copied = v
...
-WARM_MEAN, WARM_SQUARES, WARM_HIDDEN, WARM_OUT = 2, 2, 3, 2
+WARM_MEAN, WARM_SQUARES, WARM_HIDDEN, WARM_OUT = 0, 0, 0, 0                             # cold_tail
```

> 

> The changed kernel with the last item's mixes in one pair of banks again. My term: mixes 2.01 us apart again in place of about 1.2, the last item 28.6 in place of 25.5 us: 611.4 + 3.1 = 614.5. Variant of the same theory: the waits of 0.9 us let the clock fall, as on three cores of the kernel before (31.6 us): up to 611.4 + 6.1 = 617.5 when it meets the slowest core. Rival: the gain came from the clock alone, items stay at 25.5 to 26: 611.5.

> 

> The changed kernel without the 2, 2, 3 and 2 extra matmuls of passage 12. My term: the clock falls in the waits, and from the last mean to TensorE's last instruction it takes 11.4 to 12.4 us (kernel before) in place of 10.3: 611.4 + 1.9 = 613.3. Rival: the shorter last item leaves the clock up by itself and the extra matmuls were only in the way: 610.5 to 611.

Measured: 618.0 us (615.5 to 620.7) for one pair of banks, 6.5 more. The last item takes 28.6 on three cores, 31.6 on four and 32.8 on the slowest, core 7. Its timeline shows the mixes 2.0 us apart and then the clock falling, 2.05 and 2.08 us for eight passes instead of 1.13:

```profile
586.97 1.13 PE L1974 MATMUL t_ps<-f_prob_t,t_xw 64*128 64x256 f32 x8 [0.91 <-DVE t_y_t L1665]
588.98 2.05 PE L1974 MATMUL t_ps<-f_prob_t,t_xw 64*128 64x256 f32 x8 [0.88 <-DVE t_y_t L1665]
591.91 2.08 PE L1974 MATMUL t_ps<-f_prob_t,t_xw 64*128 64x256 f32 x8 [0.88 <-DVE t_y_t L1665]
```

So the second pair of banks is worth 3.2 us by itself and 3.0 more by the clock where that falls.

Without the extra matmuls of the tail the runs took 613.0, 613.5 and 615.7 us, 1.5 to 4.2 more. From the last mean to TensorE's end it takes 11.6 us on two cores and 12.5 to 12.6 on six, instead of 10.3 on all: 1.3 to 2.3. The twelve hidden passes of core 5 take 5.49 instead of 2.86:

```profile
599.48 0.70 PE L2107 MATMUL t_ps<-t_y_t,t_mean_w 128*128 128x256 f32 x2 [0.96 <-ACT t_y_t L1543]
601.65 5.49 PE L2004 MATMUL t_ps<-t_y_t,t_w 128*128 128x256 f32 x12 [1.47 <-DVE t_y_t L1781]
```

## Why the prediction was right, and where it was not

The range and the direction held, and the forecast was 3.0 us above the median. Not all of its steps did, and that the sum came out so close is in part luck. The steps:

- **Start to first scores, 2.5 forecast:** 2.5 on the slowest core, 1.8 in the mean. Core 0 started only at 11.36: its projection ran at the low clock, the low bound that I had named.
- **Clock in the opening, 2.0 of 3.7:** mis-sized. All eight cores had 1.00 from 15 to 25 us. Attention took 126.3 on core 6 and takes 121.5; core 5, which had no fall, went from 122.6 to 121.4. So the clock was worth 3.6 on core 6, nearly the whole bound, by the matmuls between the steps and, as it seems, the earlier casts; and the reason for taking a little over half of it (the waits that stay open) did not come true.
- **End of attention, 0.8:** 1.1 to 1.2, by core 5 and by the kernel with the old handover.
- **Opening of the layers, 4.2, bounds 2.6 to 5.5:** the step that failed for the slowest core, with 0.8, under my low bound. In the mean it was 3.0, and 3.7 on core 6. I had added up VectorE's queue to the second sequence's first projection, 21.3 us, and it is 21.1 (131.43 to 152.49). But the stage goes on for 37 us behind that, and in it the waits for queries and maxima and a fallen clock take back what was gained. I had taken the new opening as free of new waits.
- **Query transfers and splits, 5.4:** the event of items 2 and 3 is gone on all cores, 5.8 us on core 6 (41.4 and 41.2 against twice 38.2, less the 0.4 of the tables). The size was right. The mechanism was only half right: I costed the earlier half of the rounding and the wait at nothing in the quiet items, and they do no harm only as a pair. Without the wait the halves cost 23.5 us. Nor is the late transfer harmless alone: it costs 7 us with no lay stretched, so the stretched lay is no needed part of the event.
- **Tables, 0:** wrong. I had written that the third normalisation gets free where TensorE is not waiting. In item 1 it was waiting, 0.69 us. Item 1 is shorter by 0.8 and items 3, 5, 7 and 9 by 0.4 each, some 2.4 in all; in those four the tables share the gain with the split, which ends 0.4 us earlier. The bound of 1.6 that I gave for both edits over four items was too narrow.
- **Last item, 3.0:** 3.2. **Tail, 1.9:** 2.1.

The sum came out close because the clock (1.6 more than taken), the tables (2.4), item 10 (0.5) and smaller ones outweighed the layers' opening (3.4 less). That these cancel is luck and no merit of the sum. The signs that I had named are all there: first scores near 10, a clock of 1.00 from 15 to 25 us on all cores, the layers from 131 to 133, item 2 at 38.2 without a long lay, a variance of 0.70. Of the rivals, (1) is excluded: the clock was held from 10 us on in the opening of every core and in the tail. (2) is excluded by items 2 and 3. (3) came about in mechanism, as TensorE waits 0.31 us for the held normalisation in four items, and not in size: I had feared 5.05 us in each, and the kernel before had 0.71. (4) holds for the slowest core as far as the layers' opening is concerned, not for the mean. (5) was too good by 3. As for the rule against the change, in the kernel without the wait both lays beside a split take 2.78 and 2.82 us, four times their 0.69, in every even item. The Trainium skill (GPSIMD Engine Reference, Key points) says that GpSimd shares its SBUF interfaces with VectorE and that VectorE's instructions with two SBUF inputs contend for them; the lay has two such inputs, and the trace agrees. The moved split costs VectorE nothing: from 264.56 to 269.26 on core 7 it runs beside instructions of VectorE of which none reads two tiles of SBUF, and they take what they take in item 4, beside no split (0.68 to 0.69 us for a maximum or a sum, 0.42 for a difference). The product of the normalised input, which I had feared for, comes at 271.01, when the split is over.

What stays open is why the layers' opening takes 54.5 us on one core and 58.7 on another in the same program. The clock is a part of it, but with the clock held on all cores 54.6 to 56.7 are left. Nor was it shown that a narrower opening would lower the time if the other events were gone, nor what the halved rounding earns.

## What to carry to other kernels

When work is started earlier, look for what it then overlaps: in this kernel half a rounding moved ahead cost 23.5 us until a wait held its consumer back, so neither edit could be priced without the other. Where TensorE had to wait, matmuls that fill the wait held its clock, and what they saved lay behind the wait, not in it: 2.3 to 4.4 us here, on the seven cores that lost the clock without them. A time that is the slowest of eight cores is set by whichever core drew the worst events, so price an edit by the mean of its stage over all cores, and expect little in the time from the removal of one event among several.

## What the runs showed of the hardware beyond that

- Where the extra matmuls stand decided whether the clock held in the opening, not only their number: 20 ahead of everything let it fall on three of eight cores, 9 on seven (by the length of the stage; the record of core 0 reads 1.00 there, but with 22 matmuls in 5 us, as at 0.50), and 9 + 3 + 6 + 3, about as many as the 20, on none. Each is one execution.
- Two engines that work beside each other can slow one of them far more than the other: the half split took 2.35 us beside other work and 2.56 beside the lays (5.12 for two), but a lay went from 0.69 to 2.8.
- Cores of one execution start differently: in the changed kernel, the projection's first two passes took 1.06 us on core 0 (first scores at 11.36) and 0.61 to 0.68 on the seven others (9.5 to 10.4).
